# Order of small steps at the front of each stage of a macaron block: scales before statistics, row constants set by VectorE, first pair's sums before its projection, logits shifted before the join

## The chip, the cores and the metric

The kernel runs on one core of one Trainium2 chip. The metric is the device time of one execution in microseconds, the median of three runs; for the kernel before it is 2778.96 us (2778.82 to 2782.81).

## The reference, cut to what matters

Three blocks with residuals over 8192 tokens of width 256: a mixture-of-experts feed-forward block, an attention block with 16 heads of 16, and the same feed-forward block again.

```python
x = x + 0.5 * ffn(layernorm(x), gate_w, w1, w2)
x = x + attn(layernorm(x), Wq, Wk, Wv, Wr, Wo)
x = x + 0.5 * ffn(layernorm(x), gate_w, w1, w2)

# ffn: 8 experts; probs = softmax(x @ gate_w.T); tokens are kept by a running sum of 0.9
# and by a capacity of 1024 an expert; y = sum over experts of prob * (gelu(x @ w1.T) @ w2.T)
# attn, per head (4 nodes a head):
logits = (x @ Wr)                                   # [B, H, S, 4]
p = softmax(logits, -1)
pos = cumsum(p, over the sequence) - p              # a soft position for each node
cos, sin = table lookups at pos, interpolated, then weighted by p and summed over the nodes
q, k = q * cos + rotate_half(q) * sin, k * cos + rotate_half(k) * sin
scores = q k^T / 4 + log(p_i . p_j + 1e-8), causal
out = softmax(scores) @ v
```

## The kernel before

The three blocks run one after the other, each as its own block of five instruction streams. The front of a feed-forward block takes 16 groups of four 128-token tiles: VectorE makes the statistics, ScalarE the square roots, both the normalised tiles, TensorE turns them and makes the gate's logits; then come routing, a threshold search, and eight experts. Attention takes its input in 32 pairs of tiles: a pair is normalised, turned and projected, its logits become probabilities, the probabilities are summed along the sequence, and the angles, the rotation and a split of q and k into three bf16 parts follow. Five pairs (the lead) are done ahead; the others are woven into the units of scores, one unit being one exponential of ScalarE, the first four of them in "short" turns of 24 units. Every engine goes through its own list in order, and semaphores tie the lists together; `AT`, `SHORT_AT` and the like say at which unit of a turn an engine takes which step. For a pair of the lead TensorE projects values and logits, then q and k, and only then the sums along the sequence.

Of the kernel before, what the change touches and what calls it, by code (L numbers as in the profile page):

```python
# [52 lines left out]
def build_ffn(nc, name, src, dst, residual, gate_w, w1, w2, table):  # L53
# [31 lines left out]
    with ExitStack() as ctx:  # L85
        def sb(n, shape, dt=F32):
            return ctx.enter_context(nc.sbuf_tensor(f"{name}_{n}", shape, dt))
# [28 lines left out]
        shift = [sb(f"shift{q}", [P, GT]) for q in range(SB)]  # L116
# [14 lines left out]
        steps = sb("steps", [P, 2 * ROUNDS, 2])  # L131
# [118 lines left out]
        with nc.Block() as block:  # L250
# [202 lines left out]
            def _(dve):  # L453
                ch = Chain(dve, dve_step)

                def statistics(g):
                    q = g % SB
                    dve.wait_ge(x_loaded[g % XB], g // XB * 16 + 16)
                    for t in range(GT):
                        ch.add(dve.bn_stats(stats[q][:, t, :], xin[g % XB][:, t, :]))  # L460
                    ch.wait()
                    if g >= SB:
                        dve.wait_ge(xn_act, g - SB + 1)
                    for t in range(GT):
                        ch.add(dve.bn_aggr(mv[q][:, t, :], stats[q][:, t, :]))
                    ch.wait()
                    dve.tensor_scalar(var[q][:, :], mv[q][:, :, 1], LN_EPS, None, ALU.add).then_inc(var_ready, 1)

                def scale(g):
                    q = g % SB  # L470
                    dve.wait_ge(std_ready, g + 1)
                    ch(dve.reciprocal(rstd[q][:, :], std[q][:, :]))
                    dve.scalar_tensor_tensor(out=shift[q][:, :], in0=mv[q][:, :, 0], scalar=-1.0, in1=rstd[q][:, :],
                                             op0=ALU.mult, op1=ALU.mult).then_inc(rstd_ready, 1)
                    for t in range(DVE_TILES[g]):
                        last = dve.tensor_scalar(xnG[g][:, t, :], xin[g % XB][:, t, :], mv[q][:, t, 0:1], rstd[q][:, t:t + 1],
                                                 ALU.subtract, ALU.mult)
                    last.then_inc(xn_dve, 1)

                for g in range(2):  # L480
                    statistics(g)
                for g in range(G):
                    if g + 2 < G:
                        statistics(g + 2)
                    scale(g)


                def by_t(a):
# [357 lines left out]
def build_attention(nc, x, Wq, Wk, Wv, Wr, Wo, q_parts, k_parts, B):  # L846
# [16 lines left out]
    KQ = 6 * HD  # L863
    KS = KQ + 2
# [120 lines left out]
    with ExitStack() as ctx:  # L985
        def sb(n, shape, dt=F32):
            return ctx.enter_context(nc.sbuf_tensor(f"at_{n}", shape, dt))

        def sem(n):
            return ctx.enter_context(nc.semaphore(f"at_{n}"))  # L990
# [56 lines left out]
        rot_a, rot_b, qkr, squares = (prods[:, n, :] for n in range(4))  # L1047
        w_in = prods[:, 0, :].rearrange("p (k n) -> p k n", k=DK)

        qT = [sb(f"qT{q}", [KS, S], BF16) for q in range(2)]  # L1050
        kT = [sb(f"kT{q}", [KS, S], BF16) for q in range(2)]
# [9 lines left out]
        shift = sb("shift", [NT, 2, P], BF16)  # L1061
# [13 lines left out]
                 "lo_ready part_stored squared sq_max_ready sq_ps bounded_ready "  # L1075
                 "s_ps exp_ready av_done u_taken val_ready o_ready max_ps max_taken "
                 "top_ready topT_ps shift_ready shift_loaded max_step "
                 "oT_ps oT_copied post_ps post_summed abs_ready").split()
        s = {n: sem(n) for n in names}
        res_loaded = [sem(f"res_loaded{q}") for q in range(2)]  # L1080
        out_stored = [sem(f"out_stored{q}") for q in range(2)]
# [52 lines left out]
        with nc.Block() as block:  # L1134
# [94 lines left out]
            def _(pool):  # L1229
                ch = Chain(pool, s["pool_step"])  # L1230
# [13 lines left out]
                ch(pool.tensor_copy(ident_b[:, :], ident[:, :]))  # L1244
                pool.tensor_scalar(minus_b[:, :], ident[:, :], -1.0, None, ALU.mult).then_inc(s["consts_ready"], 1)
                ch(pool.memset(eps_t[:, :], EPS))
                for q in range(2):
                    ch(pool.memset(qT[q][KQ:KS, :], 0.0))
                    ch(pool.memset(kT[q][KQ:KS, :], 1.0))
                ch(pool.memset(late_qk[:, :], 0.0))  # L1250
                pool.affine_select(out=late_qk[:, :], in_=late_qk[:, :], compare_op=ALU.is_ge, fill=NEG,
                                   base=0, pattern=[[-1, P]], channel_multiplier=1).then_inc(s["consts_ready"], 1)
# [69 lines left out]
            def _(act):  # L1322
# [104 lines left out]
                def lead(new, fin):  # L1427
                    (copy_turned, copy_v_logits, copy_outputs, softmax_exp, square, high_part, middle_part, low_part, trig,
                     copy_qk, next_rsqrt) = steps(new, fin)
                    for step in (copy_turned, copy_v_logits, copy_qk, softmax_exp, next_rsqrt, square, high_part, middle_part,  # L1430
                                 low_part, trig):
                        step()
# [26 lines left out]
            def _(dve):  # L1459
                ch = Chain(dve, s["dve_step"])  # L1460
# [5 lines left out]
                def statistics(t):  # L1466
                    dve.wait_ge(s["x_loaded"], t * 16 + 16)
                    for g in range(G):
                        ch.add(dve.bn_stats(stats[:, g, :], xin[:, g, :]))
                    ch.wait()  # L1470
                    for g in range(G):
                        ch.add(dve.bn_aggr(mv[:, g, :], stats[:, g, :]))
                    ch.wait()
                    dve.tensor_scalar(var[:, :], mv[:, :, 1], LN_EPS, None, ALU.add).then_inc(s["var_ready"], 1)

                def normalise(t):
                    dve.wait_ge(s["rs_ready"], t * 2 + 2)
                    dve.wait_ge(s["var_ready"], t + 1)

                    ch(dve.tensor_tensor(rs1[:, :], rs0[:, :], rs0[:, :], ALU.mult))  # L1480
                    ch(dve.tensor_tensor(rs1[:, :], rs1[:, :], var[:, :], ALU.mult))
                    ch(dve.tensor_scalar(rs1[:, :], rs1[:, :], -0.5, 1.5, ALU.mult, ALU.add))
                    ch(dve.tensor_tensor(rs1[:, :], rs1[:, :], rs0[:, :], ALU.mult))
                    if t > 0:
                        dve.wait_ge(s["xnT_ps"], t)
                    for g in range(G):
                        last = dve.tensor_scalar(xn[:, g, :], xin[:, g, :], mv[:, g, 0:1], rs1[:, g:g + 1], ALU.subtract, ALU.mult)
                    last.then_inc(s["xn_ready"], 1)
# [182 lines left out]

                statistics(0)
                normalise(0)

                def head_start(new, fin):
                    if fin is not None:
                        turn_weights()
                        rotate(fin, 0)
                    shift_logits(new)
                    if fin is not None:  # L1680
                        rotate(fin, 1)
                    node_softmax(new)
                    statistics(new + 1)
                    if fin is not None:
                        join_halves()
                    positions(new)
                    whole_positions()
                    first_angles(new)
                    count_turns()
                    angles(new)  # L1690
                    absolute_angles(new)

                def lead(new, fin):
# [7 lines left out]
                    for c in (0, 2):  # L1701
# [1 line left out]

                AHEAD = ("weights", "rotate", "rotate_2", "join", "shift", "softmax", "positions", "whole", "first_angles",
                         "count_turns", "angles", "absolute", "statistics")
                AT = {"weights": (1, 1, 2), "rotate": (2, 2, 4), "rotate_2": (2, 6, 6), "join": (3, 7, 8), "squares": (11, 19, 44),
                      "bound": (17, 23, 58), "residual": (None, 10, 22), "shift": (6, 5, 14), "softmax": (8, 9, 18),
                      "positions": (9, 13, 28), "whole": (10, 13, 29), "first_angles": (11, 14, 31), "count_turns": (12, 15, 33),
                      "angles": (13, 16, 36), "absolute": (14, 17, 38), "statistics": (10, 18, 41), "normalise": (17, 25, 60)}
                PRODUCTS_AT = ({18: (1, 3), 20: (0, 2)}, {28: (0,), 29: (1,), 30: (2,), 31: (3,)}, {70: (0,), 74: (1,), 78: (2,), 82: (3,)})  # L1710
# [2 lines left out]
                def unit(u, at, kind, new, fin, post):  # L1713
# [5 lines left out]
                    more = new is not None and new + 1 < TP  # L1719
                    step = [name for name in AT if AT[name][kind] == at and not (new == LEAD and name in AHEAD)]  # L1720
                    per = 2 if kind == SHORT else 1
# [62 lines left out]
            def _(pe):  # L1784
# [69 lines left out]
                def begin_visit(v):  # L1854

                    need_none = scores_bounded(pe, v, held)
                    pe.wait_ge(qk_loaded[v % 2], 96 * sum(len(visits[w][0]) for w in range(v % 2, v + 1, 2)))
                    with pe.If(need_none < 1):
                        score_rows(v)
                        pe.wait_ge(s["shift_loaded"], v * 32 + 64)  # L1860
# [122 lines left out]
                def lead(new, fin):  # L1983
                    (turn_inputs, project_values, turn_outputs, output, sums_before, turn_rotated, take_high_off,
                     take_middle_off, turn_squares, project_qk) = steps(new, fin, early=True)
                    for step in (turn_inputs, project_values, project_qk, sums_before, turn_rotated, take_high_off,
                                 take_middle_off, turn_squares):
                        step()
# [35 lines left out]

                def first_visit():
                    pe.wait_ge(s["consts_ready"], 3)
                    begin_visit(0)
                    for u in range(2):
                        scores(u)
# [62 lines left out]
```

## Time and profile before

| | before |
|---|---|
| median of three runs | 2778.96 us |
| the profiled execution, its span | 2778.75 us, 2777.0 us |
| TensorE matmul busy | 2428.1 us (87%) |
| TensorE weight load busy | 1876.2 us (68%) |
| VectorE busy | 1627.0 us (59%) |
| ScalarE busy | 1709.3 us (62%) |
| GpSimd busy | 933.4 us (34%) |

The first feed-forward block fills the span up to about 345.8 us, where the first load of attention is issued. In the timeline each line is a run of like instructions: start, length, engine, source line, what is written from what, and in brackets how long the engine had been idle before, and what ended that. An engine's share of busy time is an average over stages with different limits; what a step is worth is read from the wait that ends last where it stands.

### The profile page before, as it was taken

How to read it: one execution, taken by the hardware profiler on the slowest of the kernel's cores; microseconds unless marked ns; L12 is line 12 of the kernel's file. 1: busy time of each engine (PE TensorE's matmuls, PEld its weight loads, DVE VectorE, ACT ScalarE, POOL GpSimd, SP SyncE). 2: the span in 40 equal slices, each digit the busy share in tenths (PEclk: the TensorE clock that was granted, in tenths of full speed). 3: DMA queues.
4: the chain of work that ended last, by engine and by line, in shares of the span. 5: the costliest groups of instructions: out<-in, count | busy, mean ns of one | idle time of the engine just before them, and what ended most of it. 6: DMA issues, size and time to landing. Idle time of an engine off the chain costs nothing. (4 is left out here: it accounts for less than half of the span.)

```text
span 2777.0 us, 102912 instructions
## 1 busy us (share of the span) xinstructions
PE 2428.1 (87%) x45278; PEld 1876.2 (68%) x45278; DVE 1627.0 (59%) x3400; ACT 1709.3 (62%) x2183; POOL 933.4 (34%) x1511
## 2 busy tenths in 40 slices
PE   7388645688999999999999999999999999972887
PEld 4255422466787888887787878778788888842554
DVE  7833179788776777566766656677642111167431
ACT  7222134557778787778778777877777767662221
POOL 1178710233222224422222442222243222110787
PEclk9598866799999999999999999999999999986988
DMA  6656511212212122212212221221222111162565
GB/s 225 180 98 107 71 42 31 64 55 59 60 56 63 54 58 62 73 55 67 55 56 65 68 66 55 66 57 56 62 77 59 48 43 51 51 213 69 108 105 72
DMA packets 185103, 207.18 MB, mean 75 GB/s; under 512 B 35984, under 2 KB 151712, under 8 KB 184480
## 3 DMA queue, kind: packets, MB, share of 16 engines
q1 hardware_dynamic: 158880, 165.60, 19.9%
q0 software_dynamic: 24576, 34.10, 7.7%
q8 instruction: 386, 6.32, 1.0%
q14 instruction: 109, 0.89, 0.1%
q10 hardware_dynamic: 1152, 0.26, 0.0%
HBM read 131.68 MB, written 76.02 MB: 75 GB/s over the span
## 5 line engine op out<-in xcount | busy, mean ns | idle before, releaser
L1816 PEld LDWEIGHTS at_mix<-at_val,at_ew 128*64 128x64 f32 x34816 | 1214.0, 137 | 191.3 <-issue 19.8
L1338 ACT ACTIVATE at_ew<-at_ring 128x1024 f32<-128x1024 f32 (+1 forms) x1280 | 1125.4, 898 | 329.7 <-PE at_ring L1798 322.4
L1816 PE MATMUL at_mix<-at_val,at_ew 128*64 128x68 f32 x34816 | 1251.0, 223 | 1.6 <-issue 0.7
L1798 PE MATMUL at_ring<-at_qT,at_kT 98*64 98x512 bf16 (+3 forms) x5120 | 694.0, 351 | 37.4 <-ACT at_ew L1338 25.9
L1259 POOL TENSOR_SCALAR_AFFINE_SELECT at_ew<-at_ew 128x256 f32<-128x256 f32 x512 | 248.8, 488 | 1026.2 <-ACT at_ew L1338 1024.7
L1623 DVE TENSOR_TENSOR at_mixed<-at_mix,at_prob 128x272 f32<-128x272 f32 x256 | 112.3, 439 | 483.2 <-PE at_mix L1816 480.5
L1798 PEld LDWEIGHTS at_ring<-at_qT,at_kT 98*64 98x64 bf16 x5120 | 224.2, 111 | 95.7 <-ACT at_ew L1338 40.8
L1281 POOL TENSOR_TENSOR at_val<-at_vo,at_val 128x256 f32<-128x256 f32 x384 | 273.8, 733 | 7.5
L356 POOL DMA_INDIRECT out_dram<-ffn_xn,ffn_idx_all x128 | 202.9, 1586 | 52.1 <-issue 34.4
L1881 PE MATMUL at_side<-at_w_all,at_turned 128*64 128x512 f32 (+1 forms) x1024 | 202.8, 542 | 17.5 <-ACT at_turned L1354 13.2
L346 POOL DMA_INDIRECT ffn_xn<-table,ffn_idx_all x128 | 125.0, 976 | 276.4 <-DMA ffn_idx_all<-ffn_idx_hi 238.1
L670 DVE TENSOR_SCALAR ffn_xn<-ffn_bank,ffn_slot_score 128x256 f32<-128x256 f32 x128 | 61.8, 484 | 216.9 <-PE ffn_bank L825 141.5
L1560 DVE TENSOR_REDUCE at_sums<-at_prods 128x256 f32<-128x1024 f32 (+1 forms) x110 | 153.2, 1392 | 8.8 <-issue 4.1
L813 PE MATMUL ffn_bank<-ffn_xn,ffn_w1T 128*128 128x512 f32 x256 | 132.8, 667 | 24.1 <-issue 24.1
L1881 PEld LDWEIGHTS at_side<-at_w_all,at_turned 128*64 128x64 f32 x1024 | 71.0, 145 | 111.4 <-issue 67.1
L1628 DVE TENSOR_REDUCE at_summed<-at_mixed 128x136 f32<-128x544 f32 x128 | 142.3, 1111 | 4.4
L825 PE MATMUL ffn_bank<-ffn_w2T,ffn_xn 128*128 128x256 f32 x512 | 123.7, 393 | 19.0 <-DVE ffn_xn L670 8.0
L446 ACT ACTIVATE ffn_xn<-ffn_bank 128x512 f32<-128x512 f32 x64 | 38.2, 597 | 158.4 <-PE ffn_bank L813 122.0
L825 PEld LDWEIGHTS ffn_bank<-ffn_w2T,ffn_xn 128*128 128x128 f32 x512 | 91.7, 191 | 52.4 <-issue 23.0
L432 ACT ACTIVATE ffn_w1T<-ffn_pair 128x512 f32<-128x512 f32 x16 | 9.6, 597 | 169.9 <-PE ffn_pair L794 156.7
L1271 POOL TENSOR_TENSOR at_val<-at_prob,at_eps_t 128x32 f32<-128x32 f32 (+1 forms) x128 | 40.2, 327 | 219.7 <-PE at_mix L1816 219.6
L813 PEld LDWEIGHTS ffn_bank<-ffn_xn,ffn_w1T 128*128 128x128 f32 x256 | 53.9, 217 | 85.2 <-issue 84.2
(249 smaller groups left out, 2705.1 us busy)
## 6 DMA issues: line engine op xcount, KB each, us to landing
table<-ffn_xn SPq DMA_DIRECT2D x32, 512.0 KB, 6.4
q_parts<-at_parts SPq DMA_DIRECT2D x64, 192.0 KB, 2.6
k_parts<-at_parts SPq DMA_DIRECT2D x64, 192.0 KB, 3.0
at_qT<-q_parts SPq DMA_DIRECT2D x128, 96.0 KB
at_kT<-k_parts SPq DMA_DIRECT2D x64, 192.0 KB
ffn_front<-in_L_attn_x_dram SPq DMA_DIRECT2D x16, 512.0 KB, 4.8
ffn_w_in<-in_L_ffn_w_dram SPq DMA_DIRECT2D x32, 256.0 KB, 3.8
at_xin<-out_dram SPq DMA_DIRECT2D x32, 256.0 KB, 6.8
```

What stands on the lines that cost most here:

```text
L346: pool.indirect_dma_start(out=rows[e % 2][:, j, :], out_offset=None, in_=table, in_offset=bass.IndirectOffsetOnAxis(ap=idx_all[:, e * J + ...
L356: pool.indirect_dma_start(out=dst, out_offset=bass.IndirectOffsetOnAxis(ap=idx_all[:, e * J + j:e * J + j + 1], axis=0), in_=y[e % 2][:, j ...
L813: last = pe.matmul(bank[n % 2][:, :], w1T[q][:, k, f * P:(f + 1) * P], xeT[:, k, s * 512:(s + 1) * 512], start=(k == 0), stop=(k == DK - 1))
L825: last = pe.matmul(bank[2 + j % 2][:, 0:D], hT[:, f, j * P:(j + 1) * P], w2T[q][:, f, :], start=(f == 0), stop=(f == FK - 1))
L1259: pool.affine_select(out=late, in_=late, compare_op=ALU.is_ge, fill=0.0, base=0, pattern=[[0, 2], [1, P]], channel_multiplier=-1).then_inc ...
L1281: pool.tensor_tensor(val[q][:, tiles, :, 0:HD], vv.unsqueeze(2).to_broadcast([P, CH, K, HD]), val[q][:, tiles, :, HD].unsqueeze(3).to_broa ...
L1338: act.activation(ew[u % NE_BUF][:, a:b], ring[u % 2][:, a:b], ACT.Exp).then_inc(s["exp_ready"], 1)
L1560: ch(dve.tensor_reduce(sums[:, c:c + n, :].rearrange("p c n -> p (c n)"), prods[:, c:c + n, :].rearrange("p c (n k) -> p (c n) k", k=K), A ...
L1628: ch(dve.tensor_reduce(summed[:, :, :], mixed[:, :, :, :].rearrange("p t k w -> p t w k"), AX.X, ALU.add))
L1798: lastm = pe.matmul(ring[u % 2][h:h + HALF, at:at + (CH - t) * P], kT[q][:, kc + j * P + h:kc + j * P + h + HALF], qT[q][:, qc + t * P:qc ...
L1816: m = pe.matmul(mix[block_of[u] % 2][h:h + HALF, t * K * VW:(t + 1) * K * VW], ew[u % NE_BUF][:, col + h:col + h + HALF], val[q][:, tile0 ...
L1881: lastm = pe.matmul(side[h:h + HALF, g * 512:g * 512 + n], turned[0][:, g * DK + k, h:h + HALF], w_all[:, k, first:first + n], start=(k == ...
```

## The change

In the feed-forward front VectorE takes the scales of a group ahead of the statistics of the group after next. The two constant rows under q and k (two buffers each) are set by VectorE after its first normalisation, no longer by GpSimd, and TensorE waits for them before the first visit. For the first pair, TensorE makes the sums along the sequence before it projects q and k, and ScalarE takes that pair's exponential and next reciprocal root before the copy of q and k. In the short turns the logits' shift moves from unit 6 to unit 3, and the join of the rotated halves from unit 3 to unit 4.

```diff
                 for g in range(2):
                     statistics(g)
                 for g in range(G):
+                    scale(g)
                     if g + 2 < G:
                         statistics(g + 2)
-                    scale(g)
...
                 ch(pool.memset(eps_t[:, :], EPS))
-                for q in range(2):
-                    ch(pool.memset(qT[q][KQ:KS, :], 0.0))
-                    ch(pool.memset(kT[q][KQ:KS, :], 1.0))
                 ch(pool.memset(late_qk[:, :], 0.0))
...
                 def lead(new, fin):          # ScalarE
                     (copy_turned, copy_v_logits, copy_outputs, softmax_exp, square, high_part, middle_part, low_part, trig,
                      copy_qk, next_rsqrt) = steps(new, fin)
+                    if new == 0:
+                        for step in (copy_turned, copy_v_logits, softmax_exp, next_rsqrt, copy_qk, trig):
+                            step()
+                        return
                     for step in (copy_turned, copy_v_logits, copy_qk, softmax_exp, next_rsqrt, square, high_part, middle_part,
                                  low_part, trig):
                         step()
...
                 statistics(0)                # VectorE, attention
                 normalise(0)
+                for q in range(2):
+                    dve.memset(qT[q][KQ:KS, :], 0.0).then_inc(s["rows_set"], 1)
+                    dve.memset(kT[q][KQ:KS, :], 1.0).then_inc(s["rows_set"], 1)
...
-                AT = {"weights": (1, 1, 2), "rotate": (2, 2, 4), "rotate_2": (2, 6, 6), "join": (3, 7, 8), "squares": (11, 19, 44),
-                      "bound": (17, 23, 58), "residual": (None, 10, 22), "shift": (6, 5, 14), "softmax": (8, 9, 18),
+                AT = {"weights": (1, 1, 2), "rotate": (2, 2, 4), "rotate_2": (2, 6, 6), "join": (4, 7, 8), "squares": (11, 19, 44),
+                      "bound": (17, 23, 58), "residual": (None, 10, 22), "shift": (3, 5, 14), "softmax": (8, 9, 18),
...
                 def lead(new, fin):          # TensorE
                     (turn_inputs, project_values, turn_outputs, output, sums_before, turn_rotated, take_high_off,
                      take_middle_off, turn_squares, project_qk) = steps(new, fin, early=True)
+                    if new == 0:
+                        turn_inputs()
+                        project_values()
+                        steps(new, fin)[4]()
+                        pe.wait_ge(s["pos_taken"], 1)
+                        project_qk()
+                        return
...
                 def first_visit():           # TensorE
                     pe.wait_ge(s["consts_ready"], 3)
+                    pe.wait_ge(s["rows_set"], 4)
                     begin_visit(0)
```

## Rows read from the trace of the kernel before

**Rows 1.** The timeline at the start of attention, 328 to 400 us.
```profile
349.62 1.45 DVE L1474 TENSOR_SCALAR at_var<-at_mv 128x2 f32<-128x2 f32 x1
...
352.95 1.80 POOL L1248 MEMSET at_qT<- 2x2048 bf16 x1
...
353.16 3.64 DVE L1487 TENSOR_SCALAR at_xn<-at_xin,at_mv,at_rs 128x256 f32<-128x256 f32 x2
...
368.41 0.29 DVE L1499 TENSOR_REDUCE at_small<-at_lexp 128x32 f32<-128x128 f32 x1 [4.85 <-ACT at_lexp L1376]
...
377.02 0.74 DVE L1487 TENSOR_SCALAR at_xn<-at_xin,at_mv,at_rs 128x256 f32<-128x256 f32 x2
```

**Rows 2.** The timeline at the front of the first feed-forward block.
```profile
11.21 1.58 ACT L383 ACTIVATE ffn_xn<-ffn_front,ffn_shift,ffn_rstd 128x256 f32<-128x256 f32 x3 [2.00 <-DVE ffn_shift L473]
```

**Rows 3.** The timelines of VectorE and of ScalarE in the second short turn.
```profile
567.49 1.12 DVE L1602 TENSOR_TENSOR at_prods<-at_prods 128x512 f32<-128x512 f32 x1
...
569.29 0.31 ACT L1376 ACTIVATE at_lexp<-at_logit 128x128 f32<-128x128 f32 x1 [3.60 <-DVE at_logit L1494]
```

More of the change, by code:

```diff
@@ L1077, in build_attention @@
                  "top_ready topT_ps shift_ready shift_loaded max_step "
-                 "oT_ps oT_copied post_ps post_summed abs_ready").split()
+                 "oT_ps oT_copied post_ps post_summed abs_ready rows_set").split()
         s = {n: sem(n) for n in names}
```

## The prediction

> The kernel is a chain of three stages, so a microsecond taken from the lead-in of a stage moves the end, unless a later wait takes it back. TensorE's attention work is not shortened.
>
> Attention lead-in [rows 1]. GpSimd's four row memsets (1.80 us each) overlap VectorE's first normalisation, and VectorE is slow meanwhile: 1.45 us for the variance, 3.64 for two normalised tiles that take 0.74 later. Without them xn should come about 4.5 us sooner (2.9 + 1.3, and a little from the small steps between). VectorE's own memsets fall where it waits for the first logits. Then VectorE waits 4.85 us for the first pair's exponential, which ScalarE runs behind the query/key copy; with the sums first most of that goes, some 4 us, the copy then ending just as the angles are ready. Together 8.5 us.
>
> Front of both feed-forward stages [rows 2]. ScalarE waits 2.00 us for the first scales, which stand behind the third group's statistics. With the scales first it starts about 2 us sooner; in the steady part ScalarE has no gaps, so no more than that: 2 us in each front, 4 in all.
>
> Short turns [rows 3]. ScalarE waits 3.60 us for logits that are shifted only after the join; its two halves take nearly 2 us. Moved ahead, each of the three turns that are not head-started gets back 1 to 1.8 us, unless VectorE then hands the softmax over late: 3 us in all.
>
> Sum: 8.5 + 4 + 3 = 15.5 us, so 2763.5.
>
> The strongest way to the other side: VectorE, in order, blocks on the logits copy ahead of the join in the short turns, so that rotation and the softmax run 3 to 5 us late in each, while the lead-in gains are swallowed by later waits on loads: 2786 us.
>
> I expect 2763.5 us, 2755 to 2770; faster by over 0.2% 0.90, within 0.2% 0.07, slower 0.03.

## The result and the profile after

The changed kernel took 2771.37 us (median of six runs, 2769.12 to 2775.78); six runs of the kernel before, three of them new and run beside it, took 2784.16 us (2778.82 to 2786.47). The ratio is 0.9959, with a 95% interval of 0.9949 to 0.9969: 11.4 us faster, 8.6 to 14.2. The prediction had started from 2778.96 us, the median of the first three runs alone.

| | before | after |
|---|---|---|
| profiled execution, its span | 2778.75, 2777.0 us | 2770.62, 2768.9 us |
| TensorE matmul busy | 2428.1 | 2421.5 |
| VectorE busy | 1627.0 | 1628.3 |
| ScalarE busy | 1709.3 | 1709.3 |
| GpSimd busy | 933.4 | 931.8 |

Nothing much is saved in busy time; what changed is waiting. The timeline of the changed kernel at the start of attention answers [rows 1] (start, length, engine, line, what is written from what, idle time before and what ended it):

```profile
349.92 0.30 DVE L1475 TENSOR_SCALAR at_var<-at_mv 128x2 f32<-128x2 f32 x1
...
351.52 0.74 DVE L1488 TENSOR_SCALAR at_xn<-at_xin,at_mv,at_rs 128x256 f32<-128x256 f32 x2
...
352.53 0.91 DVE L1676 MEMSET at_qT<- 2x1024 uint32 x1 [0.27 <-issue]
...
353.81 1.76 DVE L1677 MEMSET at_kT<- 2x2048 bf16 x1 [0.38 <-issue]
...
359.50 0.29 DVE L1494 TENSOR_REDUCE at_small<-at_logit 128x32 f32<-128x128 f32 x1 [0.70 <-ACT at_logit L1360]
...
360.49 0.29 DVE L1500 TENSOR_REDUCE at_small<-at_lexp 128x32 f32<-128x128 f32 x1 [0.38 <-ACT at_lexp L1373]
...
361.59 0.46 PE L1927 MATMUL at_side<-at_prob,at_before 128*128 128x128 f32 x2 [2.45 <-issue]
...
362.90 5.35 PE L1885 MATMUL at_side<-at_w_all,at_turned 128*64 128x512 f32 x16 [0.68 <-DVE at_pos L1512]
...
367.44 0.96 DVE L1539 SCALAR_TENSOR_TENSOR at_angle<-at_cs,at_angle 128x768 f32<-128x768 f32 x1
368.30 1.02 ACT L1415 ACTIVATE at_qk<-at_side 128x1024 f32<-128x1024 f32 x1 [5.18 <-PE at_side L1885]
...
369.34 1.28 ACT L1403 ACT_TABLE_LOAD   x1
...
370.63 1.06 ACT L1403 ACTIVATE at_cs<-at_angle 128x1024 f32<-128x1024 f32 x1
```

The two normalised tiles take 0.74 us where they took 3.64, VectorE sets the rows while it would wait for the logits, and its wait for the exponential fell from 4.85 us to 0.38. But the projection of q and k takes 5.35 us (3.65 before), and ScalarE waits 5.18 us for it. So the sine of the angles, the last line, starts 2.23 us after the angles are ready (368.40); before, it started 0.03 us after them.

At the front of the first feed-forward block, ScalarE's own timeline after answers [rows 2]; the stretch shown holds the first five groups, the fifth cut off by its end:

```profile
9.13 0.20 ACT L378 ACTIVATE ffn_std<-ffn_var 128x4 f32<-128x4 f32 x1 [1.52 <-DVE ffn_var L467]
9.42 1.58 ACT L383 ACTIVATE ffn_xn<-ffn_front,ffn_shift,ffn_rstd 128x256 f32<-128x256 f32 x3
11.67 0.20 ACT L378 ACTIVATE ffn_std<-ffn_var 128x4 f32<-128x4 f32 x1 [0.67 <-DVE ffn_var L467]
11.95 1.58 ACT L383 ACTIVATE ffn_xn<-ffn_front,ffn_shift,ffn_rstd 128x256 f32<-128x256 f32 x3
...
14.48 1.59 ACT L383 ACTIVATE ffn_xn<-ffn_front,ffn_shift,ffn_rstd 128x256 f32<-128x256 f32 x3
...
17.02 1.58 ACT L383 ACTIVATE ffn_xn<-ffn_front,ffn_shift,ffn_rstd 128x256 f32<-128x256 f32 x3
...
19.55 0.60 ACT L383 ACTIVATE ffn_xn<-ffn_front,ffn_shift,ffn_rstd 128x256 f32<-128x256 f32 x1
```

The same engine before had more waits than the first one, in the lines behind [rows 2]:

```profile
13.79 1.58 ACT L383 ACTIVATE ffn_xn<-ffn_front,ffn_shift,ffn_rstd 128x256 f32<-128x256 f32 x3 [0.90 <-DVE ffn_shift L473]
...
19.38 1.59 ACT L383 ACTIVATE ffn_xn<-ffn_front,ffn_shift,ffn_rstd 128x256 f32<-128x256 f32 x3 [0.42 <-DVE ffn_shift L473]
21.61 1.02 ACT L391 ACTIVATE ffn_front<-ffn_pair 128x1024 f32<-128x1024 f32 x1 [0.65 <-PE ffn_pair L703]
```

Four waits, 2.00, 0.90, 0.42 and 0.65 us, are gone; 0.67 is left as a new one. The eighth group's tiles start at 27.15 us after against 30.41 before.

For the second short turn, lines of ScalarE's, of VectorE's and of TensorE's timeline after answer [rows 3]:

```profile
559.29 0.31 ACT L1373 ACTIVATE at_lexp<-at_logit 128x128 f32<-128x128 f32 x1 [1.39 <-DVE at_logit L1495]
...
571.04 1.02 ACT L1379 ACTIVATE at_parts<-at_side 128x1024 bf16<-128x1024 f32 x1 [7.09 <-PE at_side L1949]
```
```profile
558.65 0.28 DVE L1494 TENSOR_REDUCE at_small<-at_logit 128x32 f32<-128x128 f32 x1
558.97 0.29 DVE L1495 TENSOR_TENSOR at_logit<-at_logit,at_small 128x128 f32<-128x128 f32 x1
559.17 1.13 DVE L1602 TENSOR_TENSOR at_prods<-at_prods 128x512 f32<-128x512 f32 x1
560.23 1.13 DVE L1603 TENSOR_TENSOR at_prods<-at_prods 128x512 f32<-128x512 f32 x1
561.28 0.43 DVE L1624 TENSOR_TENSOR at_mixed<-at_mix,at_prob 128x272 f32<-128x272 f32 x1
561.74 1.06 DVE L1629 TENSOR_REDUCE at_summed<-at_mixed 128x136 f32<-128x544 f32 x1
...
563.35 0.28 DVE L1500 TENSOR_REDUCE at_small<-at_lexp 128x32 f32<-128x128 f32 x1
...
564.05 0.52 DVE L1502 TENSOR_TENSOR at_prob<-at_lexp,at_small 128x128 f32<-128x128 f32 x1
```
```profile
564.68 0.77 PE L1927 MATMUL at_side<-at_prob,at_before 128*128 128x128 f32 x2 [3.05 <-issue]
...
569.03 1.97 PE L1949 MATMUL at_side<-at_ident,at_prods 128*128 128x128 f32 x8
```

Before, TensorE's lines of the same work were these:

```profile
570.57 0.75 PE L1798 MATMUL at_ring<-at_qT,at_kT 98*64 98x512 bf16 x4 [2.86 <-ACT at_ew L1338]
572.38 0.80 PE L1923 MATMUL at_side<-at_prob,at_before 128*128 128x128 f32 x2
...
576.76 1.11 PE L1945 MATMUL at_side<-at_ident,at_prods 128*128 128x128 f32 x8
```

ScalarE's wait fell from 3.60 to 1.39 us. The kernel was 7.80 us ahead there, so the exponential (569.29 to 559.29) came 2.2 us sooner still; but the sums that use the probabilities (572.38 to 564.68) came 0.1 us later. VectorE shows why: behind the shift it has the two halves of the join and the mixed values without a gap, and comes to the exponential, which was ready at 559.60, at 563.35. TensorE's wait of 2.86 us for ScalarE became one of 3.05 us ahead of the sums; the profile puts it down to issue, but it ends 0.11 us after the probabilities (564.05 and 0.52 us).

### The profile page after: what moved, and what is told of

Read it like the earlier page. It is cut to its first block and busy times, and to the rows that moved or that the text cites. A ratio compares the mean times of both kernels' runs of the same rounds, so it can differ in the third digit from the quotient of the medians.

```text
span 2768.9 us, 102913 instructions
## 1 busy us (share of the span) xinstructions
PE 2421.5 (87%) x45278; PEld 1874.3 (68%) x45278; DVE 1628.3 (59%) x3404; ACT 1709.3 (62%) x2183; POOL 931.8 (34%) x1507
## 5 line engine op out<-in xcount | busy, mean ns | idle before, releaser
L813 PE MATMUL ffn_bank<-ffn_xn,ffn_w1T 128*128 128x512 f32 x256 | 122.5, 623 | 27.1 <-issue 27.1
```

Source lines behind the costliest of these rows:

```text
L813: last = pe.matmul(bank[n % 2][:, :], w1T[q][:, k, f * P:(f + 1) * P], xeT[:, k, s * 512:(s + 1) * 512], start=(k == 0), stop=(k == DK - 1))
```

## The experiments

Six kernels were run. Beside each but the last, which was run once, stand the median, the ratio to the kernel before run on the same chip, and its 95% interval. The table gives the length of each stage in the one profiled execution of each kernel but the last, worked out from starts of instructions in the traces (stretches: start of the program to the first reduction of the router's softmax; from there to the first gather of an expert; to the first load of attention; to the first exponential of a unit; the 96 units of the short turns; the other units; to the statistics of the second block; to its router's softmax; to its first gather; to the end).

| us | before | after | front only | lead-in only | no short turns | short turns only | rows only |
|---|---|---|---|---|---|---|---|
| front 1 | 52.08 | 48.52 | 48.65 | 51.82 | 48.88 | 52.06 | 52.08 |
| routing 1 | 76.25 | 77.12 | 77.05 | 76.32 | 77.19 | 76.20 | 76.23 |
| experts 1 | 217.43 | 220.44 | 217.63 | 218.84 | 218.96 | 216.39 | 217.94 |
| attention lead-in | 170.19 | 162.98 | 170.33 | 163.32 | 162.88 | 170.01 | 165.84 |
| short turns | 180.10 | 180.75 | 180.05 | 177.86 | 179.70 | 181.02 | 179.56 |
| other units | 1720.64 | 1718.21 | 1720.06 | 1719.81 | 1719.46 | 1719.75 | 1718.75 |
| to block 2 | 21.61 | 21.74 | 22.16 | 23.17 | 23.36 | 23.52 | 23.66 |
| front 2 | 47.79 | 44.48 | 44.67 | 47.04 | 44.36 | 46.91 | 47.52 |
| routing 2 | 75.96 | 75.84 | 76.07 | 75.74 | 75.81 | 76.05 | 75.73 |
| experts 2 | 214.97 | 218.81 | 218.38 | 217.55 | 218.34 | 217.96 | 222.64 |

**The scales ahead of the statistics, alone.** In `front_only` the kernel before has one hunk of the change:

```diff
                 for g in range(G):
+                    scale(g)
                     if g + 2 < G:
                         statistics(g + 2)
-                    scale(g)
```

> The kernel before with the scales ahead of the statistics in both feed-forward fronts, and nothing else of the change. In the traces of before and after, the two fronts end 3.55 and some 3.3 us sooner, but each expert stage that follows gives some 3.8 us back, mostly where GpSimd's sixth scatter issue of an expert takes 2.55 to 2.65 us instead of 1.72 to 2.01. Theory A, the give-back follows from the moved front: the fronts gain 3 to 4 us each, the sixth issues are again near 2.6 us, and the time is within 2 us of before (ratio 0.9993 to 1.0007). Theory B, the give-back came by chance in one execution: the sixth issues are near 1.8 us, and the kernel is some 7 us faster (ratio near 0.9975).

Measured: 2776.59 us, ratio 0.9977 (0.9967 to 0.9987), 6.4 us faster. The fronts are 3.4 and 3.1 us shorter, the first expert stage is as long as before, and the sixth issues of the second to fifth expert take 1.68 to 2.06 us. The second expert stage is 3.4 us longer than in the kernel before, whose profile has the shortest of all. Theory A falls, and the time is the one that theory B gave: the fronts keep most of what they gain, and the long sixth issues do not follow from them. The first routing stage takes 0.8 us back.

**The lead-in of attention alone.** `lead_in_only` has the rows set by VectorE and the order of the first pair; fronts and short turns are put back:

```diff
                 for g in range(G):
-                    scale(g)
                     if g + 2 < G:
                         statistics(g + 2)
+                    scale(g)
...
-                AT = {... "join": (4, 7, 8), ... "shift": (3, 5, 14), ...}
+                AT = {... "join": (3, 7, 8), ... "shift": (6, 5, 14), ...}
```

(the lines with a minus are those of the changed kernel, from which it was made)

> The kernel before with the changes of the attention lead-in alone: VectorE sets the constant rows, and the first pair's sums and exponential come first; the feed-forward fronts and the short turns are as before. Theory A, the lead-in is what makes the kernel faster: the first unit of attention comes 6.5 to 7.5 us sooner after the stage's start, and the time is 6 to 8 us below before (ratio 0.997 to 0.998). Theory B, the lead-in's gain is taken back by later waits on loads: less than 3 us (ratio above 0.999). The expert stages have the front of before here, so the sixth scatter issues should be near 1.8 us if they follow from the front's timing.

Measured: 2773.33 us, ratio 0.9966 (0.9953 to 0.9978), 9.5 us faster. The lead-in is 6.9 us shorter (170.19 to 163.32). Theory A stands. The sixth issues take 1.69 to 2.04 us, as with the moved front alone, so the front's timing does not decide them. Stages that this kernel leaves as they were moved as well in its one profile: the short turns are 2.2 us shorter, the expert stages 1.4 and 2.6 us longer.

**The constant rows alone.** `rows_only` is the kernel before with the four memsets on VectorE and TensorE's wait for them:

```diff
-                for q in range(2):
-                    ch(pool.memset(qT[q][KQ:KS, :], 0.0))
-                    ch(pool.memset(kT[q][KQ:KS, :], 1.0))
...
+                for q in range(2):
+                    dve.memset(qT[q][KQ:KS, :], 0.0).then_inc(s["rows_set"], 1)
+                    dve.memset(kT[q][KQ:KS, :], 1.0).then_inc(s["rows_set"], 1)
...
+                    pe.wait_ge(s["rows_set"], 4)
```

> The kernel before with the constant rows set by VectorE instead of GpSimd, and nothing else of the change. Theory A, both halves of the lead-in count: the first normalised tiles are ready 4.9 us sooner after the start of the stage, the order of the first pair adds some 2 us to that, so with the rows alone the first unit of attention comes 4 to 5 us sooner and the time is 4 to 5 us below before (ratio 0.9982 to 0.9986). Theory B, the order of the first pair is what counts, and VectorE's four memsets push its next work back: under 1.5 us (ratio above 0.9994).

Measured: 2779.31 us beside 2785.50, ratio 0.9971 (0.9960 to 0.9983), 8.1 us faster; the lead-in is 4.35 us shorter. Theory B falls, and A's gain for the stage holds; the time fell by more than that, and the interval (4.7 to 11.1 us) leaves open by how much. VectorE's timeline in this kernel:

```profile
350.00 0.17 DVE L1471 TENSOR_SCALAR at_var<-at_mv 128x2 f32<-128x2 f32 x1
...
351.07 0.17 DVE L1479 TENSOR_SCALAR at_rs<-at_rs 128x2 f32<-128x2 f32 x1
...
351.47 0.74 DVE L1484 TENSOR_SCALAR at_xn<-at_xin,at_mv,at_rs 128x256 f32<-128x256 f32 x2
```

With GpSimd's memsets gone, every one of these lines is short. Before, the middle one took 0.96 us and started during GpSimd's second memset, with which it ended; the lines of the two engines before show it:

```profile
351.10 1.80 POOL L1249 MEMSET at_kT<- 2x2048 bf16 x1
```
```profile
351.77 0.16 DVE L1481 TENSOR_TENSOR at_rs<-at_rs,at_var 128x2 f32<-128x2 f32 x1
351.96 0.96 DVE L1482 TENSOR_SCALAR at_rs<-at_rs 128x2 f32<-128x2 f32 x1
```

The memset ended at 352.90, the tensor_scalar at 352.92; the tensor_tensor beside it took its 0.16 us under the same memset.

**The short turns put back.** `no_short_turns` is the changed kernel with the old units of shift and join:

```diff
-                AT = {... "join": (4, 7, 8), ... "shift": (3, 5, 14), ...}
+                AT = {... "join": (3, 7, 8), ... "shift": (6, 5, 14), ...}
```

> The changed kernel with the shift and the join of the short turns put back as they were. Theory A (from the trace after: ScalarE's wait for the logits falls from 3.60 to 1.39 us in the second short turn, but TensorE then waits 3.05 us for the probabilities, which VectorE delivers no sooner): the short turns bring nothing, the time is within 1.5 us of the changed kernel, and between the fifth pair's head start and the end of the short turns it loses no time. Theory B (the prediction): the turns bring 1 to 1.8 us each, so this kernel is 3 to 5 us slower than the changed one.

Measured: 2770.16 us, ratio 0.9948 (0.9935 to 0.9961), against 0.9959 for the whole change. Theory B wanted this kernel 3 to 5 us slower than the changed one, a ratio of 0.9970 to 0.9977, which lies outside this kernel's interval; the changed kernel's own ratio is uncertain by 0.001 either way, so the two together speak against theory B, and the next kernel tests it more directly. The short turns took 179.70 us here, 180.75 in the changed kernel.

**The short turns alone.** `short_turns_only` is the reverse: the kernel before with the new units.

```diff
-                AT = {... "join": (3, 7, 8), ... "shift": (6, 5, 14), ...}
+                AT = {... "join": (4, 7, 8), ... "shift": (3, 5, 14), ...}
```

> The kernel before with the shift at unit 3 and the join at unit 4 of the short turns, and nothing else of the change. Theory A (the wait only moves: ScalarE gets its logits some 2 us sooner, but VectorE, which is busy without a gap there, delivers the probabilities at the same time, and TensorE waits for them): the time is within 2 us of before, and from the first unit of attention to the end of the short turns it takes as long as before or up to 2 us longer (ratio 0.9993 to 1.0007). Theory B (the prediction's third term): 3 to 5 us faster (ratio 0.9982 to 0.9989).

Measured: 2785.21 us beside 2785.50, ratio 0.9996 (0.9987 to 1.0005). Theory B's 0.9982 to 0.9989 is all but outside; A stands. TensorE's and ScalarE's lines of its second short turn repeat those of the changed kernel:

```profile
570.37 0.77 PE L1923 MATMUL at_side<-at_prob,at_before 128*128 128x128 f32 x2 [3.06 <-issue]
...
574.73 1.97 PE L1945 MATMUL at_side<-at_ident,at_prods 128*128 128x128 f32 x8
```
```profile
564.99 0.31 ACT L1376 ACTIVATE at_lexp<-at_logit 128x128 f32<-128x128 f32 x1 [1.61 <-DVE at_logit L1494]
```

**What lengthens an expert stage.** In `no_weight_reload` the changed kernel's weight loads in the expert loop are cut to one partition:

```diff
-                    sp.dma_start(w1_in[q][:, :, :], w1_v[e + 2]).then_inc(w_loaded[q], 16)
-                    sp.dma_start(w2_in[q][:, :, :], w2_v[e + 2]).then_inc(w_loaded[q], 16)
+                    sp.dma_start(w1_in[q][0:1, :, :], w1_v[e + 2][0:1]).then_inc(w_loaded[q], 16)
+                    sp.dma_start(w2_in[q][0:1, :, :], w2_v[e + 2][0:1]).then_inc(w_loaded[q], 16)
```

> The changed kernel, in which the loads of the weights of the third to eighth expert of both feed-forward blocks are cut to one of 128 partitions (those experts so work with older weights in the other partitions; everything else is unchanged). It asks what makes the sixth scatter issue of an expert long. Theory A, the weight loads on the same transfer engines hold it up: the sixth issues fall from about 2.6 to 1.56 us, as in the experts that have no load behind them, and each expert stage is 3 to 4 us shorter. Theory B, VectorE's work on the indices of the expert after next holds it up: they stay at 1.8 to 2.6 us, as their timing against VectorE decides.

Measured in a single run: 2775.81 us, with expert stages of 217.66 and 220.00 us against 220.44 and 218.81 in the changed kernel: one shorter by 2.8 us, one longer by 1.2, both within what the other kernels show. Of the sixth issues of the second to fifth expert, those that have index work of VectorE and a weight load beside them, five took 1.68 to 1.89 us and three 1.56; in those three experts the fifth issue took 2.74 to 2.77 us instead. GpSimd's timeline, once in the changed kernel, once in the kernel with the rows alone, once here:

```profile
2609.96 2.59 POOL L356 DMA_INDIRECT out_dram<-ffn_xn,ffn_idx_all  x1 [0.30 <-issue]
```
```profile
2646.44 2.56 POOL L356 DMA_INDIRECT out_dram<-ffn_xn,ffn_idx_all  x1 [0.30 <-issue]
```
```profile
2616.22 1.72 POOL L356 DMA_INDIRECT out_dram<-ffn_xn,ffn_idx_all  x1 [0.30 <-issue]
```

Theory A falls: with 1 of 128 partitions loaded, one issue in each of these experts is still long. Among the second to fifth experts of the eight kernels, the length goes with the start of VectorE's copy of the tile numbers: where that starts some 0.5 us ahead of the issue, the issue takes 2.55 to 2.68 us, where it starts 1.2 to 2.2 us ahead, 1.56 to 2.06, where it starts 3.41 us ahead, 1.56, and the fifth issue, 1.56 us or so elsewhere, is the long one (2.74 to 2.77). What stays the same is where the long issue ends: of 64 issues over 1.66 us, 63 end either 3.09 to 3.11 or 3.81 to 3.88 us behind the start of that copy. In the sixth expert the copy and SyncE's transfer of the indices come as well, but neither VectorE's comparisons for a later expert nor a weight load follow, and every issue from the third on takes 1.55 to 1.57 us. The long ones occur in kernels whose feed-forward code is that of before (the rows alone, the short turns alone) as well as in the changed one. That VectorE's work on the indices holds the issue up fits all of this; it was not isolated by a run, and the small loads that remained are not excluded. Nor are these issues the whole scatter: up to the first expert's sixth issue, ahead of all the long ones, the second expert stage takes 33.3 to 36.6 us.

## Why the prediction was wrong in its time, and right in its direction

The prediction said 2763.5 us, 15.5 us below 2778.96: 8.5 from the lead-in of attention, 4 from the fronts of the two feed-forward blocks, 3 from the short turns. Measured were 2771.37 us and a gain of 11.4 us (8.6 to 14.2).

**The main cause of the measured gain is waiting taken out at the start of stages, in two places: the lead-in of attention, 7.2 us shorter in the traces, and the two feed-forward fronts, 6.9 us shorter together, of which 0.9 came back in the routing behind the first.** With the lead-in's changes alone the kernel was 9.5 us faster (6.1 to 13.1), with the scales ahead of the statistics alone 6.4 us (3.6 to 9.2), with the short turns alone 1.1 us (1.4 slower to 3.6 faster, so nothing that can be told from zero). The lead-in and the fronts together, without the short turns, gave 14.5 us (10.9 to 18.1), so these two add up. Which of the two is larger the intervals leave open.

**The step that failed is the third term: 1 to 1.8 us back in each of three short turns.** ScalarE's wait for the shifted logits was rightly read, and moving the shift ahead of the join of the rotated halves did shorten it, from 3.60 to 1.39 us in the second short turn. It was no wait that set the end. The exponential feeds VectorE's softmax, and already before the change VectorE came to it late, as its lines there show:

```profile
568.84 0.42 DVE L1494 TENSOR_TENSOR at_logit<-at_logit,at_small 128x128 f32<-128x128 f32 x1
569.18 0.43 DVE L1623 TENSOR_TENSOR at_mixed<-at_mix,at_prob 128x272 f32<-128x272 f32 x1
569.64 1.07 DVE L1628 TENSOR_REDUCE at_summed<-at_mixed 128x136 f32<-128x544 f32 x1
570.74 0.20 DVE L1629 RECIPROCAL at_recip<-at_summed 128x8 f32<-128x8 f32 x1
571.05 0.29 DVE L1630 TENSOR_TENSOR at_vo<-at_summed,at_recip 128x128 f32<-128x128 f32 x1
571.26 0.28 DVE L1499 TENSOR_REDUCE at_small<-at_lexp 128x32 f32<-128x128 f32 x1
```

The exponential was done at 569.60 us, and VectorE took it up at 571.26; with the change it was done at 559.60 and taken up at 563.35. VectorE was busy there without a gap, with the rotation, the join and the mixed values; the same work stood ahead of the softmax in either order, so the probabilities came no sooner (0.1 us later, measured from a kernel that was 7.8 us ahead there). So TensorE, which had waited 2.86 us for ScalarE, waited 3.05 us ahead of the sums along the sequence instead. Then the turning of the rotated tiles took 1.97 us in place of 1.11, at a lower clock: the granted clock over the 7 us from the sums on was 0.52 of full speed, against 0.68 before. In three kernels with the new order the short turns took 180.75 to 181.20 us, in five with the old one 177.86 to 180.10. The prediction named the condition (unless VectorE hands the softmax over late), and put it behind an "unless", although the trace of the kernel before showed VectorE without idle time ahead of the softmax.

**The lead-in: right in mechanism, a little too large.** The removal of GpSimd's memsets was put at 4.5 us; with VectorE setting the constant rows, and nothing else changed, the lead-in was 4.35 us shorter. The kernel's time fell by 8.1 us with that (4.7 to 11.1); what the rest of it is, if it is more than scatter, is not shown. Before, each of VectorE's first four tensor_scalar instructions of attention ended 0.03 to 0.15 us behind the memset that ran beside it (the second of them took 0.96 us in place of 0.17), while a tensor_tensor under the same memset took its usual 0.16. The Trainium skill, "SBUF — State Buffer", section "Who interferes with whom", states that VectorE in its two-port modes, which tensor_scalar can enter and tensor_tensor cannot, and GpSimd take a shared pair of ports whole, and that the one that comes second is blocked until the other is done. The trace agrees, with 0.96 us against 0.17 and with ends that follow the memsets' by 0.03 to 0.15 us.

The order of the first pair was put at 4 us; with the rows and the order the lead-in was 6.9 to 7.3 us shorter in four kernels, so the order brought 2.5 to 3.0. VectorE's wait for the exponential did fall from 4.85 to 0.38 us. What took part of it back is the projection of q and k, which now runs behind the sums: 5.35 us instead of 3.65, and only behind its copy does ScalarE load the table for the sine. The windows of that stretch, before and then after, show the clock (the stretch and its length; busy time and instructions of TensorE's matmuls and weight loads, VectorE, ScalarE and GpSimd; then the granted clock as a share of full speed, and the DMA share and rate):

```profile
363.40:367.20 3.80, 3.65 (x16) 1.06 (x16) 0.16 (x1) 0.05 (x2) 0.00 (x0) 1.00 0.00 0
```
```profile
362.90:368.30 5.40, 5.35 (x16) 1.46 (x16) 5.16 (x10) 0.21 (x2) 0.00 (x0) 0.68 0.00 0
```

The same 16 matmuls ran at 2.4 GHz before and partly at 1.2 GHz after (1.00 and 0.68): TensorE had waited 2.45 us for the probabilities and 0.68 us for the positions ahead of them, where before it had waited 0.87 us. The prediction had "the copy then ending just as the angles are ready"; the angles were ready at 368.40 us, the copy ended at 369.32, and with the table load behind it the sine started at 370.63, 2.23 us after the angles; before, the table was loaded while the angles were made, and the sine started 0.03 us after them. So 4.47 us less waiting for the exponential came to some 2.3 at the sine.

**The fronts: right in mechanism, too small.** With the scales ahead of the statistics ScalarE did begin its first tiles 1.8 us sooner, against 2 forecast. The prediction gave no more than that, since ScalarE has no gaps in the steady part; but before that part there were three more waits (0.90 and 0.42 us for VectorE's scales, 0.65 for TensorE's turned tiles), which went as well. The fronts became 3.6 and 3.3 us shorter, 6.9 together, of which the routing behind the first took back 0.9.

**The starting point.** The prediction took 2778.96 us, the median of three runs, as the time to subtract from. The next runs of the same kernel were 2785.52, 2786.47 and 2786.27, and two later sets had medians of 2784.13 (14 runs) and 2785.50 (17 runs). From the six-run median of 2784.16, the same 15.5 us lead to 2768.7. So 5.2 us of the 7.9 us by which the time lies above 2763.5 are the starting point, and 2.7 are the sum (the medians differ by 12.8 us; by the ratio the gain is 11.4). That the sum is no further off is in part luck: in the traces the lead-in gave 1.3 us less than its 8.5 and the short turns nothing of their 3, and the fronts, put 2 us too low, made up for some of that. A good part of the scatter lies in the expert stages: the stage of the second block took 214.97 to 222.64 us in eight traces, one of each kernel, in no order that follows what had been changed, and the profiled execution of before has the shortest of all. That is also why the two profiled executions differ by only 8.1 us: there the changed kernel's expert stages are 3.0 and 3.8 us longer. That the moved front causes this is not borne out: with the scales ahead alone, the first expert stage took 217.63 us, against 217.43 before, and the second, 218.38, lies among those of the three other kernels with the old front (217.55, 217.96 and 222.64).

**The strongest way to the other side** (VectorE blocking on the logits, with 3 to 5 us lost in each short turn, and the lead-in's gain swallowed by waits on loads) did not come: in the second short turn VectorE reached the shift at 558.65 us, and the logits were there at 556.22; and with the lead-in's changes alone the kernel was 9.5 us faster at its end.

## What to carry to other kernels

A shorter wait is worth something only if the engine behind it is not itself full: ask of each term of a sum which wait ends last once this one is gone, and read the next engine's rows for idle time first. Setting constants on GpSimd was not free here, where VectorE's first instructions ran beside it (4.35 us of the lead-in); put them where the engine that does them would wait. And take the starting point from enough runs: with a scatter of some 10 us, three of them misplaced the whole range.

## What the runs showed of the hardware that was not expected

VectorE's memset of two rows of 2048 bf16 zeros ran as 1024 uint32 in 0.91 us, that of ones as 2048 bf16 in 1.76 us. The Trainium skill, "VectorE: DVE Perf Modes", section "Zero memsets can be issued as uint32 (trn2)", states that a memset takes one cycle for an element of whatever type, and that zeros can be issued at 4 bytes an element; the two lengths agree with that.

An expert's result goes out in eight scatter issues of GpSimd (indirect DMAs). In the second to fifth expert one of them was longer than the 1.55 to 1.65 us of the others: mostly the sixth, with 1.68 to 2.68 us, in three experts of one kernel and two of another the fifth, with 2.74 to 2.77, and once the seventh, with 2.06. It goes with when VectorE's index work for a later expert starts beside it: of 64 such issues in eight traces, 63 end 3.09 to 3.11 or 3.81 to 3.88 us behind the start of that work, whenever they began, and a stage can stay at the long or at the short value for several experts in a row (2.59, 2.56, 2.61 and 2.57 us in the second stage of the changed kernel, 1.78, 1.78, 2.01 and 1.85 in that of before). That this work is the cause was not isolated by a run, and why one issue alone is long stays open.
